# Time mix folded into two weight sets, with the next chunk's products a step ahead

## The diff under test

`xk @ W` is written as `h @ (mix W) + sh @ ((1 - mix) W)`. GpSimd builds both sets of weights during attention (`W16` and the new `WX`), so the mixed rows of the first mix and their splits are gone, and each product of keys, values and gates (`kvr`) has 12 matmuls of 512 columns in place of 6. The normalised rows `xl` and `xn3` are made by ScalarE in place of VectorE. The products of chunk s + 1 are issued in step s, four of six ahead of the transposes of `h2N`. The orders of all engines in a step change, `xn3` has two buffers, and a chunk's scatter comes a step later, the last chunk's at the end.

The diff, cut to its core:

```diff
             def first_rs(a):
                 pool.wait_ge(tm_var, a + 1)
-                g.tensor_tensor(rs1, ve1, neghalf[:, 0:2 * CT].rearrange("p (a b) -> p a b", a=2), ALU.pow).then_inc(tm_rs, 1)
-            def first_difference(a):
-                pool.wait_ge(h_t, a + 1)
-                difference(dT, hT).then_inc(d_t, 1)
+                own.link(g.tensor_tensor(rs1, ve1[:, 0:2], neghalf[:, 0:2 * CT].rearrange("p (a b) -> p a b", a=2), ALU.pow))
+                g.tensor_tensor(shift1, ve1[:, 2].unsqueeze(1).to_broadcast([P, 2, CT]), rs1, ALU.mult).then_inc(tm_norm, 1)
...
-                if tm:
-                    for m in range(3):
-                        for k in range(KC):
-                            pool.wait_ge(mix_hi, s * 6 + 2 * m + k + 1)
-                            minus(mix16[:, m, k, LO], mixf[:, k], mix16[:, m, k, HI]).then_inc(mix_lo, 1)
                 if cm:
                     mixed2_lo(0)
                     mixed2_lo(1)
-                if s == NC:
-                    split_w1(NE - 1)
...
+            def first_norm(c):
+                need(act, y_in, c)
+                for i in range(CT):
+                    ins = a.activation(xl[:, i], tiles_of(c, i, 1).squeeze(1), ACT.Identity, bias=shift1[:, 0, i:i + 1], scale=rs1[:, 0, i:i + 1])
+                ins.then_inc(xl_done, 1)
+            def front_high(c):
                 act.wait_ge(h_ps, c + 1)
                 for k in range(KC):
-                    ins = a.activation(pad(hT, k), fold(PS[:, k]), ACT.Copy, scale=vec[:, LN1, k:k + 1])
-                ins.then_inc(h_t, 1)
+                    ins = a.activation(hT16[:, k, HI, :, 1:], fold(PS[:, k]), ACT.Copy)
+                ins.then_inc(h_hi, 1)
...
+                        if f == 3 and tm:
                             rw_high(0)
-                        if f == 4:
-                            rw_high(1)
-                        if f == 6 and nx:
-                            front_rows(s + 1)
-                elif tm:
-                    rw_high(0)
+                        if f == 6 and rt:
+                            scores_out()
+                else:
+                    if tm:
+                        rw_high(0)
+                    if rt:
+                        scores_out()
+                if nx:
+                    front_rows(s + 1)
+                    front_high(s + 1)
+                if tm:
                     rw_high(1)
-                    front_rows(s + 1)
                 if nx:
-                    front_transposed(s + 1)
+                    key_out(s + 1, 0)
+                if cm:
+                    act.wait_ge(x2_rs, s)
+                    need(act, routed_sent, (c - 1) * (2 * CT * 16))
+                    for i in range(CT):
+                        ins = a.activation(xn3[:, c % 2, i], tiles_of(c, i, 1).squeeze(1), ACT.Identity, bias=shift3[:, i:i + 1], scale=rs3[:, i:i + 1])
+                    ins.then_inc(xn3_done, 1)
+                if nx:
+                    value_out(s + 1, 0)
+                    gate_out(s + 1, 0)
+                if rt:
+                    act.wait_ge(sm_in, r + 1)
+                    chunk = gate[:, r * CT:(r + 1) * CT]
+                    a.activation(chunk, chunk, ACT.Exp).then_inc(sm_exp, 1)
                 if tm:
                     act.wait_ge(y_rs, s + 1)
                     for i in range(CT):
                         ins = a.activation(h2N[:, i], yN[:, i], ACT.Copy, scale=rs2[:, i:i + 1])
                     ins.then_inc(h2_n, 1)
+                if nx:
+                    key_out(s + 1, 1)
+                    first_norm(s + 1)
+                if tm:
                     act.wait_ge(h2_ps, s + 1)
                     for k in range(KC):
-                        ins = a.activation(pad(h2T, k), fold(PS[:, H2_BANKS[k]]), ACT.Copy, scale=vec[:, LN2, k:k + 1])
+                        ins = a.activation(h2T[:, k, :, 1:], fold(PS[:, H2_BANKS[k]]), ACT.Copy, scale=vec[:, LN2, k:k + 1])
                     ins.then_inc(h2_t, 1)
+                if nx:
+                    value_out(s + 1, 1)
+                    gate_out(s + 1, 1)
             front_rows(0)
-            front_transposed(0)
+            first_norm(0)
+            front_high(0)
+            for o in range(KC):
+                key_out(0, o)
+                value_out(0, o)
+                gate_out(0, o)
...
+            def front_low(c):
+                dve.wait_ge(h_hi, c + 1)
+                for k in range(KC):
+                    ins = v.tensor_tensor(hT16[:, k, LO, :, 1:], fold(PS[:, k]), hT16[:, k, HI, :, 1:], ALU.subtract)
+                ins.then_inc(h_lo, 1)
...
             def step(s, tm, cm, rt, nx):
-                c = s - 1
-                if tm:
-                    mix(s, 1)
-                    mix(s, 2)
+                c, r = s - 1, s - 2
                 if cm:
                     dve.wait_ge(d2_t, s)
...
-                if rt:
-                    dve.wait_ge(x3_hi, c)
-                    for k in range(KC):
-                        ins = v.tensor_tensor(x3T[:, k, LO], PS[:, 6 + k], x3T[:, k, HI], ALU.subtract)
-                    ins.then_inc(x3_lo, 1)
                 if tm:
                     wkv(s, 0)
                 if rt:
-                    gates(s - 2)
-                if tm:
-                    wkv(s, 1)
-                if rt:
-                    places(s - 2)
+                    dve.wait_ge(x3_hi, r + 1)
+                    for k in range(KC):
+                        ins = v.tensor_tensor(x3T[:, k, LO], PS[:, 2 + k], x3T[:, k, HI], ALU.subtract)
+                    ins.then_inc(x3_lo, 1)
                 if nx:
                     front(s + 1)
                 if tm:
...
+                    wkv(s, 1)
                 if nx:
-                    first_norm(s + 1)
+                    front_low(s + 1)
                 if cm:
                     dve.wait_ge(r2_out, s * 2)
                     for p in range(2):
...
                     n = own.mark(v.scalar_tensor_tensor(rows, r2N, 0.5 / WS, rows, ALU.mult, ALU.add))
                     dve.wait_ge(dve_step, n)
                     stats(st3, mv3, lambda i: tiles_of(c, i, 1).squeeze(1))
-                    v.tensor_scalar(ve3, mv3[:, :, 1], 1e-5, None, ALU.add).then_inc(x2_var, 1)
-                if nx:
-                    mix(s + 1, 0)
...
+                    own.mark(v.tensor_scalar(ve3[:, 1], mv3[:, :, 0], -1.0, None, ALU.mult))
+                    v.tensor_scalar(ve3[:, 0], mv3[:, :, 1], 1e-5, None, ALU.add).then_inc(x2_var, 1)
+                if tm:
...
+                if rt:
+                    gates(r)
+                    places(r)
...
+            def kvr(c, i):
+                o, m = i // 3, i % 3
+                if i == 0:
+                    pe.wait_ge(h_lo, c + 1)
+                if i == 2:
+                    need(pe, y_in, c)
+                if i >= 4:
+                    pe.wait_ge(kvr_out, c * 6 + i - 3)
+                pairs = []
+                for k in range(KC):
+                    pairs.append((w(k, WTK + D * m + P * o), lambda part, k=k: hT16[:, k, part, :, 1:]))
+                    pairs.append((lambda part, k=k: WX[:, k, part, D * m + P * o:D * m + P * (o + 1)], lambda part, k=k: hT16[:, k, part, :, 0:SQ]))
+                product(fold(PS[:, KVR_BANKS[i]]), pairs).then_inc(kvr_ps, 1)
             def step(s, tm, cm, rt, nx):
                 c, r = s - 1, s - 2
...
+                if nx:
+                    pe.wait_ge(kvr_out, 6 * (s + 1))
+                    wo(s + 1)
                 if rt:
-                    pe.wait_ge(xn3_done, c)
-                    need(pe, h2_t, min(s, NC))
-                    transposed((6, 7), xn3, x3_ps)
-                if tm:
-                    need(pe, y_var, s)
-                    kvr(1, WTV)
-                    kvr(2, WTR)
-                if rt:
-                    pe.wait_ge(x3_lo, c)
...
-                if nx:
-                    pe.wait_ge(kvr_out, s * 6 + 6)
-                    wo(s + 1)
+                    pe.wait_ge(xn3_done, r + 1)
+                    pe.wait_ge(kvr_out, 6 * min(s + 1, NC))
+                    pe.wait_ge(y_in, min(s, NC))
+                    transposed((2, 3), xn3[:, r % 2], x3_ps)
                 if cm:
                     pe.wait_ge(mix2_lo, c * 4 + 4)
-                    pe.wait_ge(h2_t, s)
+                    need(pe, x2_var, c)
                     rows_out(6, lambda i: [(lambda part, k=k: mix216[:, 1, k, part, P * i:P * (i + 1)], w(k, WR2, D)) for k in range(KC)], r2_ps)
...
                     for f in range(6):
                         key(f)
                 if rt:
-                    takers()
-                if tm:
-                    pe.wait_ge(rw_lo, s * 2 + 2)
-                    pe.wait_ge(kvr_out, s * 6 + 4)
-                    rows_out(2, lambda i: [(lambda part, k=k: rw16[:, k, part, P * i:P * (i + 1)], w(k, WTO, D)) for k in range(KC)], wout_ps)
...
+                    choose()
```

(102 more changed lines are left out.)

187 lines of the change are left out of this document (101 added, 86 removed).

## What the kernel has to compute

```python
h = rmsnorm(layernorm(x), ln1_w); sh = shift(h)        # shift: the row before
xk = h * time_mix_k + sh * (1 - time_mix_k)            # the same for xv, xr
k = xk @ W_key; v = xv @ W_value; r = sigmoid(xr @ W_recept)
x1 = layernorm(x) + r * wkv_scan(k, v, w, u) @ W_out
h = rmsnorm(x1, ln2_w); sh = shift(h)
xk = h * time_mix_k2 + sh * (1 - time_mix_k2); xr = ...
k2 = square(relu(xk @ W_key2)); r2 = sigmoid(xr @ W_recept2)
x = x + x1 + r2 * (k2 @ W_value2)
```

## Baseline

| | before |
|---|---|
| time, median of 3 runs | 1256.89 us (1254.14 to 1259.17) |
| profiled execution | 1259.19 us, span 1257.3 us |
| TensorE (PE) busy | 937.7 us, 75% |
| VectorE (DVE) busy | 776.2 us, 62% |
| ScalarE (ACT) busy | 554.5 us, 44% |
| GpSimd (POOL) busy | 717.4 us, 57% |
| chain that ended last | PE 58%, DVE 18%, POOL 11% |

### Its profile

How to read it: one execution, slowest core, us unless ns; L and a number is a source line. 1 busy time by engine, 2 the same in 40 slices (tenths; PEclk the granted TensorE clock), 3 DMA queues, 4 the chain that set the end, 5 groups by cost and what they waited for, 6 DMA issues and landing times.

```text
span 1257.3 us, 27263 instructions
## 1 busy us (share of the span) xinstructions
PE 937.7 (75%) x8957; PEld 709.0 (56%) x8958; DVE 776.2 (62%) x1501; ACT 554.5 (44%) x1178; POOL 717.4 (57%) x993
## 2 busy tenths in 40 slices
PE   3766999999999999742647665557234999999990
PEld 2444777777777777521324343244223888888870
DVE  6433777777777777658664947844659547323333
ACT  0332666666666666432443434325021544544530
POOL 8399666666666666243454456358489998000605
PEclk9877999999999999866778777677666999999995
DMA  7000111111111117000000002001153543221414
GB/s 270 1 19 24 35 42 40 35 42 42 33 42 36 40 42 205 5 1 0 1 1 1 1 22 80 0 34 55 48 176 114 163 142 117 63 60 48 126 43 134
DMA packets 61194, 74.78 MB, mean 59 GB/s; under 512 B 4192, under 2 KB 54496, under 8 KB 60896
## 3 DMA queue, kind: packets, MB, share of 16 engines
q1 hardware_dynamic: 53728, 49.07, 13.0%
q0 software_dynamic: 7424, 25.17, 6.1%
HBM read 53.78 MB, written 20.45 MB: 59 GB/s over the span
## 4 chain that ended last, share of the span: by engine, by line
PE 58%; DVE 18%; POOL 11%; issue 5%; ACT 5%; DMA 1%; SPq 1%; DVEq 0%; POOLq 0%; ACTq 0%
PE PS L1130 10%; PE PS L1146 9%; PE PS L724 8%; PE PS L1578 6%; PE PS L1607 6%; PE PS L1595 5%; PE PS L1568 5%; PE PS L1622 4%; POOL arena L296 3%; DVE arena L633 2%; DVE arena L631 1%; POOL arena L957 1%; PE PS L1626 1%; DVE arena L1495 1%; DVE arena L627 1%
## 5 line engine op out<-in xcount | busy, mean ns | idle before, releaser
L724 PE MATMUL PS<-arena 128*128 128x256 f16 (+2 forms) x1104 | 192.6, 344 | 121.4 <-POOL arena L296 95.1
L724 PEld LDWEIGHTS PS<-arena 128*128 128x128 f16 x1104 | 115.5, 113 | 196.3 <-POOL arena L296 70.0
L296 POOL TENSOR_TENSOR arena<-arena 128x512 f16<-128x512 f32 (+1 forms) x96 | 115.2, 1217 | 137.9 <-ACT arena L502 59.7
L1384 ACT ACTIVATE arena<-PS 128x640 f16<-128x640 f32 x128 | 90.1, 704 | 179.7 <-PE PS L1626 179.7
L1063 DVE TENSOR_TENSOR arena<-arena 128x1024 f16<-128x1024 f32 x46 | 89.4, 1955 | 98.5 <-ACT arena L989 98.4
L1476 DVE SCALAR_TENSOR_TENSOR arena<-PS,arena 128x640 f16<-128x640 f32 x128 | 105.4, 823 | 70.5 <-ACT arena L1384 70.5
L1146 PE MATMUL PS<-arena 128*128 128x256 f16 x1104 | 129.0, 279 | 22.7 <-DVE arena L1046 22.7
L1130 PE MATMUL PS<-arena 128*128 x1104 | 124.9, 273 | 10.3 <-issue 10.3
L1146 PEld LDWEIGHTS PS<-arena 128*128 x1104 | 108.2, 100 | 40.0 <-issue 23.7
L1130 PEld LDWEIGHTS PS<-arena 128*128 128x128 f16 x1104 | 106.2, 98 | 28.8 <-issue 16.0
L1505 DVE TENSOR_REDUCE arena<-PS 128x2 f32<-128x514 f32 x128 | 88.6, 692 | 54.5 <-PE PS L1595 54.5
(11 more groups left out here) (209 smaller groups left out, 1790.6 us busy)
## 6 DMA issues: line engine op xcount, KB each, us to landing
arena<-in_ctx_t SPq DMA_DIRECT2D x64, 257.0 KB, 2.8
arena<-in_w POOLq DMA_DIRECT2D x16, 1024.0 KB, 6.2
returned<-arena SPq DMA_DIRECT2D x1, 5888.0 KB, 24.1
arena<-routed SPq DMA_DIRECT2D x23, 256.0 KB, 2.7
returned<-arena SPq DMA_DIRECT2D x23, 256.0 KB, 2.2
arena<-in_b SPq DMA_DIRECT2D x23, 128.0 KB, 2.9
arena<-in_w_all SPq DMA_DIRECT2D x1, 2312.0 KB, 13.5
arena<-in_x SPq DMA_DIRECT2D x4, 512.0 KB, 7.5
```

Of the source, the lines that this page charges most:

```text
L296: return g.tensor_tensor(out, a, b, ALU.subtract)
L724: ins = te.matmul(out, lhs(a), rhs(b), start=n == 0, stop=n == last)
L1384: s.activation(PT[:, HI], PS[:, 6:8].rearrange("p a n -> p (a n)")[:, 0:5 * P], ACT.Copy, scale=P_SCALE).then_inc(pt_hi, 1)
```

## Expected

The prediction took a chain passing between engines to bound the mixing stage. Steps -29, last step -6, tail -6, first chunk +5 and attention +4 made -32 us: 1225 us, range 1196 to 1254.

## Measured

Faster: a run takes 2.6% less time than it did.

| | before | after |
|---|---|---|
| time, median | 1257.82 us (4 runs) | 1224.12 us (4 runs, 1223.24 to 1225.47) |
| ratio, 95% interval | | 0.9738 [0.9713, 0.9762] |
| span of the profiled execution | 1257.3 us | 1221.3 us |
| PE / DVE / ACT / POOL busy, us | 938 / 776 / 555 / 717 | 951 / 732 / 555 / 697 |

The account below looks back on a forecast made before the run.

Parts of the forecast that it names:

- The chain bounds the stage, not an engine: Mixing stage: no engine is full; a chain passing from engine to engine bounds it, a step taking 84.7 us.
- A full step of about 70 us by leaving out the mixes (15 us in series): Mixing stage: 14.5 us less in each of two full steps, about 6 us less in the shorter last one.
- these 15 us stand almost in series ahead of the first scan: Per chunk, six mixes on VectorE, six low halves and two differences on GpSimd were taken as nearly serial, 15 us.
- The scans can begin at once because the products run a step ahead: Mixing steps: new products need only the preceding chunk's rows, run while VectorE is busy, so scans begin with the step.
- The added matmuls cost about 5 us, in the first chunk: First chunk: its twelve-matmul products, which nothing hides, add about 5 us.
- The price of one: TensorE: 36 added matmuls per chunk take up to 15 us, about 9 us once its clock rises.
- Attention 4 us more: Attention: GpSimd builds the second weight set there, adding about 4 us.
- 6 us less in the tail: Behind the last chunk: normalised rows take 2.4 us on ScalarE instead of 8.46 us on VectorE, 6 us less.
- The rival of a clock that stays low: TensorE's clock stays low, 60 us of added matmuls outweigh 41 us gained: 1276 us; slower by over 0.5% had chance 0.09.

## Afterwards

### Why the prediction was right in its sum and wrong in its cause

The main cause of the 33.7 us is the order of TensorE's list inside a step, with the high and low half of the second scan on ScalarE and GpSimd that feed its output product, which the prediction did not name. In the old kernel the output product, which waits for both scans, stood ahead of the last two key products, the next chunk's transposes and the value product of the channel mix, which wait for no scan. In the new one it stands behind them. A step is measured here from its first channel mix instruction to that of the next, and there are three such steps in the middle of the stage. In the second of them the value product of 12.4 us began 18.5 us behind the end of the second scan before, and 5.0 us ahead of it after; that step fell from 84.1 to 63.7 us. With the output product and the halves that feed it put back to their old place in the new kernel, and nothing else undone, the time was 1267.9 us: 43.8 us more than the changed kernel and 9 us more than the old one. In the other direction, the old kernel with the output product moved behind the value product took 1253.4 us, and 1239.5 us once its eight scatters had also left their place ahead of the next channel mix. That is 19.1 of the 33.7 us, and 18.5 of the 47.0 us that the three middle steps gave.

Point by point:

- **The chain bounds the stage, not an engine: right.** TensorE's waits for low halves fell from 90.3 to 41.3 us between 534 and 850 us, while its busy time over the kernel rose from 938 to 951 us.
- **A full step of about 70 us by leaving out the mixes (15 us in series): right in direction, mis-sized, and for the wrong reason.** The steps are 65.8, 63.7 and 60.0 us. They gave 14.1, 20.4 and 12.5 us, 47.0 us in all, where 14.5, 14.5 and 6 were forecast; the 84.7 us that the forecast read as a full step were the second one's, and the first took 79.9 us. But the old kernel with four of six mixes and their halves left out took 1248.9 us, 8.7 us less, with its three steps at 236.9 us against 236.5. The step that failed is "these 15 us stand almost in series ahead of the first scan": the sum of durations was taken for a path. Removing them helped only in the first chunk (9.8 us). With the order mended in the old kernel it was the same: 8.8 us less without the four mixes, and 217.0 against 218.0 us in the three steps. The mix of the keys and its difference were never left out alone.
- **The scans can begin at once because the products run a step ahead: a part.** With all six products issued in the chunk's own step the kernel took 1230.1 us, 6 us more. The place ahead is worth 13.6 us in the three steps and costs 6.7 us in the first stretch.
- **The added matmuls cost about 5 us, in the first chunk: too low.** Without the second set the kernel took 1209.5 us, so they cost 14.7 us; in the profiled executions 11.0 of 11.8 us lay in the stretch from the stage's first sum to the first channel mix. The price of one was right: 72 such matmuls took 19.06 us in a row, which makes 9.5 us for 36, where 9 were foreseen. But that stretch holds the products of two chunks, 72 added matmuls, since the second chunk's stand a step ahead. The removed mixes gave about as much there (9.8 us in the old kernel), so this stretch hardly changed (73.35 and 72.93 us), where 5 us more were forecast.
- **Attention 4 us more: right.** Measured 5.1 us. GpSimd was busy for 56.3 us and 55.7 us of the 60 us from 60 to 120 us, before and after, while TensorE's busy time fell from 37.4 to 33.1 us. Its waits that GpSimd ended rose there from 22.3 to 26.7 us: it waits for a full GpSimd.
- **6 us less in the tail: wrong by its sign.** The tail took 6.6 us more. Making the last normalised rows fell from 8.46 to 2.07 us, but 8.46 us was not a cost of VectorE: between 480 and 800 us four such instructions took 4.0 us on average, and these four (890.59 to 899.05) ran against the split of expert weights on GpSimd (890.56 to 898.58). In the new kernel the split runs against the gates, and one comparison of 0.42 us took 4.27 us; in addition the third chunk's gates and scatter now stand ahead of the last chunk's. From VectorE's last sum of the last value product to the end of the last scatter GpSimd was busy for 18.2 of 34.9 us before (886.11 to 921.01) and for 32.5 of 42.5 us after (842.77 to 885.29). With the rows put back on VectorE the kernel took 1224.6 us, the same. With the third chunk's gates moved early it took 1222.7 us, and the last chunk's own gates ran against the split instead. That GpSimd's list sets the longer tail fits these rows, but no run took work out of it, so this cause stays open.

The rows for the kernel before are these: the group of L708 between 480 and 800 us (count | busy us, mean ns), and from the timeline the last instruction of the split that the last four ran against.

```profile
L708 DVE TENSOR_SCALAR arena<-arena 128x256 f32<-128x256 f32 x8 | 7.6, 1003 | 0.5 <-POOL arena L415 0.5
```

```profile
894.52 4.06 POOL L322 TENSOR_TENSOR arena<-arena 128x2048 f16<-128x2048 f32 x1
```

The collision of the comparison is plain in the changed kernel's timeline (start us, us, engine, line):

```profile
854.58 4.32 POOL L321 TENSOR_TENSOR arena<-arena 128x2048 f16<-128x2048 f32 x1
854.91 4.27 DVE L619 TENSOR_TENSOR arena<-arena 128x256 f32<-128x256 f32 x1
```

VectorE's instruction ends 0.28 us behind GpSimd's (859.18 and 858.90). The Trainium skill, "SBUF — State Buffer", section "Who interferes with whom", says that a VectorE instruction with two inputs in SBUF contends with a GpSimd instruction that reads SBUF, and that their shared ports are an exclusive lock. The trace agrees: the comparison took 4.27 us here and 0.42 us in the other three chunks.

So the sum came out (1225 forecast, 1224.1 measured) by luck, because errors cancelled: in the profiled executions, which differ by 36.0 us, -35 for the steps was -47.0, -6 for the tail was +6.6, +5 for the first chunk was -0.4 (unrounded cuts), +4 for attention was +5.1. The rival of a clock that stays low did not come about: TensorE's mean granted clock from 534 to 850 us was 0.74 before and 0.83 after. The clock isn't the cause of the gain either: with the output product put back, the second of the three steps had 0.85 against 0.76 in the old kernel, and took 80.2 us.

What is left open is how the steps' remaining gain divides. Between the old kernel with output product and scatter moved (steps of 218.0 us in all) and the new one with products in their own step (203.1 us) lie the fold, the front between the two scans, the gates at the end of the step, the scatter a step later and the rows on ScalarE. Leaving out four mixes gave 1 us of that, and the rows gave nothing in the whole kernel; the rest wasn't taken apart. The scatter is the likeliest part of it in the second of the three steps: the old kernel so mended took 78.2 us there, with 10.2 us of scatters in its chain, and the new one with products in their own step took 70.9 us, with none. The parts don't add up one by one either: the output product's place is worth 4.9 us in the old kernel and 43.8 us in the new one. In the old one the chain of its trace shows what stopped the gain, eight scatters of 10.1 us in all.

### What to carry to other kernels

Where engines work through fixed lists, look first for an item that waits long and stands ahead of items that don't: in the chain it shows as a large product that starts late though it needs nothing of the item ahead of it. A row's duration is worth its length only where the chain runs through it and nothing else waits beside it, so leave the work out once and measure before you sum it up. When a reorder gives less than it should, read the chain of the new trace at once, as the next wait (here eight scatters) may need only another place.

### What the runs showed of the hardware

- A matmul of 512 columns cost 0.42 us in one place and 0.26 us in another. Twelve of them took 5.00 us in the kernel before, at a granted clock of 0.54, near the 1.2 GHz level; TensorE had been idle for most of the time ahead of them (busy for 22.8 of 66 us from 534 to 600 us). In the changed kernel 72 in a row took 19.06 us, at a granted clock of 0.84:

```profile
602.82:607.82 5.00, 5.00 (x13) 1.77 (x14) 3.73 (x5) 2.44 (x4) 2.26 (x2) 0.54 0.00 0
```

```profile
551.23 19.06 PE PS L729 x72
```

```profile
551.23:570.29 19.06, 19.05 (x72) 7.62 (x72) 10.58 (x10) 4.14 (x7) 1.77 (x1) 0.84 0.00 0
```

The Trainium skill, "TensorE: Matmul & The Clock Gate", section "What's actually happening", says that the throttled clock is the default and activity releases it. The trace agrees: 0.54 behind a sparse stretch, 0.84 in a dense one.

- A scatter of 128 rows holds GpSimd's list for 0.97 us and 0.30 us of issue. With the old kernel's output product moved, the eight of a chunk took 10.1 us, and the difference behind them in the list started only then.
- An instruction's mean hides contention: the same comparison on 128x256 took 0.42 us in three chunks and 4.27 us in one.
